# A two-layer graph network: layer 0's list unit on 40 nodes in place of 48, and another place for the last key spread

**Profiler page.** How to read it: one execution, slowest core, us unless ns; L and a number is a source line. 1 busy time by engine, 2 the same in 40 slices (tenths; PEclk the granted TensorE clock), 3 DMA queues, 4 the chain that set the end, 5 groups by cost and what they waited for, 6 DMA issues and landing times.

```text
span 3710.7 us, 72345 instructions
## 1 busy us (share of the span) xinstructions
PE 2996.9 (81%) x21820; PEld 2282.3 (62%) x22121; DVE 1826.5 (49%) x4394; ACT 779.0 (21%) x2050; POOL 2705.6 (73%) x2861
## 2 busy tenths in 40 slices
PE   5689889888988898886777878877878777778777
PEld 3556656555655666655666666656666666666666
DVE  5467667666666766763333333333333333333333
ACT  1223333233333333330111111111111111111111
POOL 6777777677776777747777777777777777777775
PEclk6699999999999999996677777777776777776777
DMA  6221222122122222212222222222222222222221
GB/s 165 76 54 53 58 56 56 50 56 57 50 56 54 56 53 57 56 43 57 54 54 53 59 53 59 53 59 56 57 59 52 60 53 59 59 53 56 56 60 48
DMA packets 144293, 216.41 MB, mean 58 GB/s; under 512 B 49238, under 2 KB 97794, under 8 KB 144076
## 3 DMA queue, kind: packets, MB, share of 16 engines
q0 software_dynamic: 91136, 186.83, 19.3%
q10 hardware_dynamic: 33900, 16.84, 1.6%
q1 hardware_dynamic: 19040, 9.93, 1.0%
HBM read 205.71 MB, written 10.89 MB: 58 GB/s over the span
## 4 chain that ended last, share of the span: by engine, by line
PE 35%; POOL 31%; issue 20%; DVE 9%; DMA 3%; DVEq 2%; ACT 0%; POOLq 0%; ACTq 0%
POOL rows L546 31%; PE bank L980 9%; PE bank L1028 8%; PE bank L1040 5%; PE bank L1063 4%; PE bank L1077 2%; DMA rows<-x,index 2%; DVE spot L1605 2%; DVE agg L1521 2%; PE bank L1016 1%; DVE rank_hot L1592 1%; DVE deg L1801 1%; DVEq L1497 1%; PE bank L1004 1%; PE bank L1227 1%
## 5 line engine op out<-in xcount | busy, mean ns | idle before, releaser
L546 POOL DMA_INDIRECT rows<-x,index x1612 | 1521.5, 944 | 530.2 <-issue 482.4
L546 POOL DMA_INDIRECT rows<-x_dram,index x1236 | 1174.8, 951 | 451.7 <-issue 353.3
L980 PE MATMUL bank<-sel,rows 128*128 128x128 f32 (+1 forms) x5696 | 966.1, 341 | 407.1 <-DMA rows<-x,index 317.7
L980 PEld LDWEIGHTS bank<-sel,rows 128*128 128x128 f32 x5696 | 923.4, 251 | 534.4 <-issue 525.2
L1448 DVE TENSOR_SCALAR type_hot<-bank,lane_f 128x512 bf16<-128x512 f32 x404 | 284.3, 746 | 779.9 <-PE bank L915 779.8
L1077 PEld LDWEIGHTS bank<-win_sb,w 128*128 128x128 f32 x3200 | 487.4, 241 | 120.3 <-issue 120.3
L567 ACT CAST index<-src_col 128x4 uint32 (+1 forms) x718 | 137.9, 193 | 1904.8 <-PE bank L980 1898.0
L1077 PE MATMUL bank<-win_sb,w 128*128 128x96 f32 x3200 | 523.0, 332 | 12.0 <-DVE y L1820 12.0
L1028 PE MATMUL bank<-early,spot 128*128 128x384 bf16 x2303 | 472.4, 329 | 0.0
L1605 DVE TENSOR_TENSOR spot<-bank,place 128x1024 bf16<-128x1024 f32 (+1 forms) x329 | 357.5, 1087 | 168.8 <-PE bank L1016 128.3
L1040 PE MATMUL bank<-unit_sel,unit_x 128*128 128x384 bf16 x1833 | 402.2, 329 | 17.0 <-issue 7.7
(11 more groups left out here) (183 smaller groups left out, 1822.6 us busy)
## 6 DMA issues: line engine op xcount, KB each, us to landing
rows<-x,index POOLq DMA_INDIRECT x1612
rows<-x_dram,index POOLq DMA_INDIRECT x1236
type_row<-type_lin SPq DMA_DIRECT2D x202, 2.0 KB
x_key<-x_dram SPq DMA_DIRECT2D x1, 3120.0 KB
x_in<-x_dram ACTq DMA_DIRECT2D x12, 256.0 KB
spot<-x_key ACTq DMA_DIRECT2D x12, 256.0 KB, 3.2
x<-y_out ACTq DMA_DIRECT2D x12, 256.0 KB, 2.6
x_in<-x ACTq DMA_DIRECT2D x12, 256.0 KB
```

The source lines that it names most:

```text
L546: gp.indirect_dma_start(rows[slot][:, i, :], None, table, bass.IndirectOffsetOnAxis(index[slot][:, i:i + 1], 0)).then_inc(rows_landed[l][s ...
L980: ins = pe.matmul(win_ps[s][:, bass.ds(firsts[i] * r, SPAN * r)], rows[slot][:, i, :], sel[s][:, i * SPAN * r:(i + 1) * SPAN * r], start=F ...
```

**Timings so far.**

- time, median of 3 (lowest to highest): 3713.63 us (3713.12 to 3714.67)
- profiled execution, its own time: 3712.59 us
- its span: 3710.7 us
- TensorE matmul busy: 2996.9 us, 81%
- GpSimd busy: 2705.6 us, 73%
- VectorE busy: 1826.5 us, 49%
- ScalarE busy: 779.0 us, 21%
- layer 0's steady stretch, 220 to 1630 us: TensorE, GpSimd, VectorE busy: 1262.6, 1018.6, 955.3 us of 1410
- granted TensorE clock, 220 to 1630 and 1690 to 3700 us: 0.97 and 0.74

**Computes.**

```python
# layer 0
out = x @ W_self_w.T + W_self_b
h = jnp.einsum('nd,rdo->rno', x, W_rel)
agg = jax.ops.segment_sum(h[edge_type, src], dst, num_segments=n)
deg = jnp.maximum(segment_sum(ones, dst), 1.0)[:, None]
x = _layernorm(x + relu(out + agg / deg))
# layer 1
W_rel = jnp.einsum('rb,bio->rio', w_comp, weight)
msg = jnp.einsum('ni,rio->nro', x, W_rel)[src, etypes] * norm
x = _layernorm(x + relu(segment_sum(msg, dst) + h_bias + x @ loop_weight))
```

**Patch.** The list unit's window has 40 nodes (`UNIT_W`), so the selection and its matmul have 320 columns, and the window copy, the last product and the addition of a unit's window cover 40 nodes. The selection's counting codes stand in a tile of their own in 5 pieces of 64. The verdict, which chooses between this path and a general one, tests that each unit's reach fits 40 nodes, with two more operations. The fourth `spread_keys` moves from the third step into the lists, after `get_list` of list 9 (the tenth) and ahead of `sum_list` of list 8.

```diff
--- before.py
+++ after.py
@@ -43,7 +43,7 @@
 BATCH = 4
 QUAD = 4
 FIRST = 3
-UNIT_W = 2 * WIDTH
+UNIT_W = 40
 LIST = 4 * P
 SPREAD = 16
 
@@ -186,8 +186,10 @@
 
         key_col = sb("key_col", [P, (quads + 1) * GROUP])
         list_start = sb("list_start", [P, lists])
-        count16 = sb("count16", [P, (UNIT_W * types0 // P) * (P + 2)], F16)
-        count_codes = count16[:, :].rearrange("p (j s) -> p j s", s=P + 2)[:, :, 0:P]
+        count16 = sb("count16", [P, P], F16)
+        code_part = UNIT_W * types0 // 5
+        count_pad = sb("count_pad", [P, 5 * (code_part + 2)], F16)
+        count_codes = count_pad[:, :].rearrange("p (j s) -> p j s", s=code_part + 2)[:, :, 0:code_part]
         place16 = sb("place16", [P, LIST], F16)
         upto16 = sb("upto16", [P, P], F16)
         ones16 = sb("ones16", [P, P], F16)
@@ -672,7 +674,7 @@
                             sc.wait_ge(prod_done[l], q)
                         windows = win_sb[:, :].rearrange("p (r s x) -> p r s x", r=r, s=QUAD)[:, :, s4, :]
                         if unit:
-                            sc.copy(windows, unit_win_ps.rearrange("p (x r) -> p r x", r=r)).then_inc(win_copied[l], 1)
+                            sc.copy(windows[:, :, 0:UNIT_W], unit_win_ps.rearrange("p (x r) -> p r x", r=r)).then_inc(win_copied[l], 1)
                             return
                         sc.copy(windows.rearrange("p r (h w) -> p r h w", h=2),
                                 win_ps[s4 % 2][:, 0:WINDOW * r].rearrange("p (h w r) -> p r h w", h=2, r=r)[:, :, :, 0:WIDTH]
@@ -1044,8 +1046,8 @@
                 def sum_lists(q, first, last, after=None):
                     for i in range(first, last):
                         get_list(q, i)
-                        if i in (2, 6):
-                            spread_keys(q, (i + 2) // QUAD)
+                        if i in (2, 6, 9):
+                            spread_keys(q, (2, 6, 9).index(i) + 1)
                         if i == last - 1 and after:
                             after()
                         if i > 0:
@@ -1059,9 +1061,10 @@
                         pe.wait_ge(win_copied[l], QUAD * (q + 1))
                         if not (known(q) and q == 0):
                             pe.wait_ge(added[l], 2 * QUAD * q)
+                    whole = 2 * QUAD * WIDTH
+                    n = whole if known(q) and q < FIRST else whole - 2 * WIDTH + UNIT_W
                     for b in range(part * r // 2, (part + 1) * r // 2):
-                        ins = pe.matmul(prod_ps[:, 0:2 * QUAD * WIDTH], weights[l][:, b, :],
-                                        win_sb[:, b * 2 * QUAD * WIDTH:(b + 1) * 2 * QUAD * WIDTH],
+                        ins = pe.matmul(prod_ps[:, 0:n], weights[l][:, b, :], win_sb[:, b * whole:b * whole + n],
                                         start=b == 0, stop=b == r - 1)
                     if part:
                         ins.then_inc(prod_done[l], 1)
@@ -1152,7 +1155,6 @@
                         if s4 == 2:
                             sums(g, 2, q, ahead[0])
                             deg_sums(q)
-                            spread_keys(q, 3)
                         if s4 == 3:
                             sum_lists(q, 9, lists)
                         if within:
@@ -1354,8 +1356,12 @@
                 ins = v.tensor_scalar(checks[:, 7 + b:8 + b], half_base[:, h:h + 1], float(NB * (b + 1)), None,
                                       ALU.is_lt)
             done(ins)
-            v.tensor_reduce(worst[:, 3:4], fall[:, 0:2 * QUAD * quads].rearrange("o (q h) -> o q h", q=quads)[:, :, 2 * QUAD - 2],
-                            AX.X, ALU.min)
+            def of_units(a, h):
+                return a[:, 0:2 * QUAD * quads].rearrange("o (q h) -> o q h", q=quads)[:, :, h]
+            ends = rank_hot[0:1, 0:2 * quads].bitcast(F32)
+            done(v.tensor_tensor(ends, of_units(half_reach, 2 * QUAD - 1), of_units(half_span, 2 * QUAD - 1), ALU.add))
+            done(v.tensor_tensor(ends, ends, of_units(fall, 2 * QUAD - 2), ALU.subtract))
+            v.tensor_reduce(worst[:, 3:4], ends, AX.X, ALU.max)
             half_size = lists // 2 * units
             over = sel[0][0:1, 0:2 * half_size]
             v.wait_ge(keys_counted, 1)
@@ -1367,7 +1373,7 @@
             v.tensor_reduce(worst[:, 4:5], over[:, 0:units], AX.X, ALU.min)
             v.tensor_reduce(worst[:, 5:6], between, AX.X, ALU.max)
             done(v.tensor_reduce(worst[:, 6:7], over[:, 2 * half_size - units:2 * half_size], AX.X, ALU.max))
-            v.tensor_scalar(checks[:, 3:4], worst[:, 3:4], -float(WIDTH), None, ALU.is_lt)
+            v.tensor_scalar(checks[:, 3:4], worst[:, 3:4], float(UNIT_W), None, ALU.is_ge)
             v.tensor_scalar(checks[:, 4:5], worst[:, 4:5], float(GE - P), None, ALU.is_lt)
             v.tensor_scalar(checks[:, 5:6], worst[:, 5:6], float(P), None, ALU.is_gt)
             v.tensor_scalar(checks[:, 6:7], worst[:, 6:7], float(P), None, ALU.is_gt)
@@ -1412,8 +1418,9 @@
                 for j in range(BATCH):
                     v.tensor_scalar(place16[:, j * P:(j + 1) * P], ones_b[:, :], float(j * P), list_rank[:, 0, 0:1],
                                     ALU.mult, ALU.add)
-                for j in range(UNIT_W * types0 // P):
-                    v.tensor_scalar(count_codes[:, j, :], iota_f[:, :], float(j * P + 1), None, ALU.add)
+                v.tensor_scalar(count16[:, :], iota_f[:, :], 1.0, None, ALU.add)
+                for j in range(5):
+                    v.tensor_scalar(count_codes[:, j, :], iota_f[:, 0:code_part], float(j * code_part + 1), None, ALU.add)
                 v.tensor_scalar(upto16[:, :], iota_f[:, :], lane_f[:, 0:1], None, ALU.is_ge)
                 v.tensor_copy(ones16[:, :], ones_b[:, :])
                 v.tensor_copy(ident16[:, :], ident[:, 0:lists])
@@ -1514,11 +1521,11 @@
 
                     v.wait_ge(prod_done[l], q + 1)
                     for h in range(2 * QUAD - (1 if unit else 0)):
-                        n = 2 if unit and h == 2 * QUAD - 2 else 1
-                        to = bass.ds(at[h], n * WIDTH)
+                        n, w = (2, UNIT_W) if unit and h == 2 * QUAD - 2 else (1, WIDTH)
+                        to = bass.ds(at[h], w)
                         if not (known(q) and q == 0 and h == 0):
                             v.wait_ge(added[l], 2 * QUAD * q + h)
-                        v.tensor_tensor(agg[:, to], agg[:, to], prod_ps[:, h * WIDTH:(h + n) * WIDTH], ALU.add
+                        v.tensor_tensor(agg[:, to], agg[:, to], prod_ps[:, h * WIDTH:h * WIDTH + w], ALU.add
                                         ).then_inc(added[l], n)
 
                 def spot_degs(q, n=2 * QUAD):
@@ -1615,7 +1622,7 @@
                         v.wait_ge(slots_copied, q + 1)
                     if i >= 2:
                         v.wait_ge(list_summed, q * (lists - 1) + i - 1)
-                    v.tensor_scalar(unit_sel[i % 2][:, :].rearrange("p (j s) -> p j s", s=P), count_codes, slot_code[:, i:i + 1], None, ALU.is_equal
+                    v.tensor_scalar(unit_sel[i % 2][:, :].rearrange("p (j s) -> p j s", s=code_part), count_codes, slot_code[:, i:i + 1], None, ALU.is_equal
                                     ).then_inc(list_selected, 1)
 
                 def fast():
```

**After the run.**

| | before | after |
|---|---|---|
| time, median (lowest to highest) | 3713.38 us (3711.68 to 3714.67, 4 runs) | 3644.32 us (3641.0 to 3645.94, 4 runs) |
| profiled execution, its own time | 3712.59 us | 3644.06 us |
| its span | 3710.7 us | 3642.3 us |
| granted TensorE clock, 220 to 1560 us | 0.97 | 0.97 |

What follows compares the result with a forecast made beforehand. TensorE's savings, 45 + 47 x 0.95 = 90 us, exceed the 63 us the gathers allow, so GpSimd becomes the pace nearly throughout. Taking 55 us plus a few from the end of layer 0: 3713.6 - 58 = 3656 us, range 3640 to 3682.

Steps and rivals of the forecast that it cites:

- TensorE paced layer 0 before, GpSimd close behind: Layer 0: TensorE falls behind in quads with node work; GpSimd, at 29.6 to 29.9 us a quad, waits for index buffers.
- The gathers allow about 63 us: Layer 0: of GpSimd's 85.0 us in 72 buffer waits, about 63 us exceed the usual 0.30 us, nearly all the change can win.
- 55 of the 63 us come: Layer 0: 55 us of GpSimd's excess waiting is won, because the longest node waits, 11.2 us, won't vanish entirely.
- A few us from a shorter lag at the end of layer 0: End of layer 0: a shorter lag was to add a few us to the 55 us won.
- The two added verdict operations: The verdict's two extra operations were to cost under 1 us.
- Narrow lists, window copy and product: TensorE, each quad: 39 list matmuls at 320 columns save about 0.8 us, window copy and product 0.15 us, over 47 quads.
- The moved spread: TensorE, node product: it no longer waits behind the spread; other work fills perhaps two thirds of 65.4 us, 45 us.
- The way to slower: TensorE, waiting for rows, gets its lower clock more often: about 0.5 us more in some 45 quads, 3736 us; slower 0.03.

**Why the prediction was right, and where it was off.**

The forecast was 58 us less, 3656 us in a range of 3640 to 3682; measured were 69 us less, 3644.3 us. The main cause: the two halves of the change take some 81 to 86 us off TensorE's own pace (34.3 us the narrow unit alone, 48.8 us the moved key spread alone), and all that GpSimd's gathers leave room for becomes time, 69 us. With two of the 24 gathers of each list quad left out, the changed kernel took 3626.1 us instead of 3645.7. A node quad is, below, a quad that also does the node work of a batch.

- *TensorE paced layer 0 before, GpSimd close behind.* Right. Leaving out one of 24 gathers a quad in the kernel before won only 4.5 us of the 47 x 1.25 = 59 us that those gathers take.
- *The gathers allow about 63 us, what GpSimd stood beyond the usual 0.30 us a gather.* Right: its last gather in layer 0 came 62.9 us earlier.
- *55 of the 63 us come, as GpSimd's longest waits, at node quads, won't vanish.* This step failed. All of it came: no wait of GpSimd for an index buffer is over 0.3 us in the steady stretch. A node quad of 34.6 us and three ordinary ones of 27.3 us now take TensorE 116.5 us, while GpSimd needs 24 x (0.946 + 0.30) = 29.9 us a quad, 119.6 us for four. The next node quad took 39.4 us, and over these eight quads, 974.15 to 1213.18 us, the two are even: 239.0 us, with no wait of TensorE for rows, against 239.2. So TensorE makes up a node quad's lag in the quads that follow, with little to spare, and the index buffers are free before GpSimd comes to them.
- *A few us from a shorter lag at the end of layer 0.* It was 8.5 us between the last gather of layer 0 and the first of layer 1, and layer 1 gave 3.0 us back. The two added verdict operations, put at under 1 us, were not timed by themselves.
- *Narrow lists, window copy and product: 0.95 us a quad, 45 us.* About a third too much: alone they won 34.3 us, 0.7 us in an ordinary quad. Three list matmuls did fall from 0.65 to 0.57 us. But in front of the last sum of a run of lists TensorE's queue now stands longer for nothing that the profile shows ("issue"), 25.1 us in place of 7.4 us from 220 to 1560 us; by the program the next group's window offsets are loaded into registers there, and that these loads set the wait was not tested. The stretch of the first five lists of a quad, which holds four sums (TensorE's timeline, before, then after), went from 1024.13 - 1017.82 = 6.31 to 985.26 - 979.12 = 6.14 us, 0.17 us less, where 4 x 0.08 = 0.32 us were due; the wait in front of its last sum grew from 0.17 to 0.30 us:

```profile
1017.82 1.46 PE L1028 MATMUL bank<-early,spot 128*128 128x384 bf16 x8
...
1023.48 0.65 PE L1040 MATMUL bank<-unit_sel,unit_x 128*128 128x384 bf16 x3 [0.17 <-issue]
```

```profile
979.12 1.46 PE L1030 MATMUL bank<-early,spot 128*128 128x384 bf16 x8
...
984.69 0.57 PE L1042 MATMUL bank<-unit_sel,unit_x 128*128 128x320 bf16 x3 [0.30 <-issue]
```

- *The moved spread: 45 us, two thirds of the 65.4 us that TensorE waited in front of the fourth spread, filled with other work.* Alone it won 48.8 us, but by another split, so that the size came out near is luck. Those waits went (60.4 us from 220 to 1560 us), but 28.1 us in 11 waits of the node product for the mean came in their place, so about 32 us of idle time were won. The rest is mostly the clock, which the forecast had not priced: in the kernel before the node product ran behind an idle stretch of 4.73 us at a granted clock of 0.50, with the change at 1.00 in the quad looked at. Over 220 to 1560 us its two parts had TensorE busy for a mean of 2.07 and 1.88 us a node quad, with the spread alone for 1.11 and 1.41 us, (0.96 + 0.47) x 11 = 15.7 us. In the kernel with both halves the first part is back at 1.98 to 2.06 us in 4 of 11 node quads.
- *The way to slower, a lower clock because TensorE waits for rows.* It came in small and cost no time that shows. TensorE waited 18.0 us for rows in 1340 us; behind six of these 14 waits (1.1 to 2.8 us long) the row sum of 16 matmuls took 2.8 to 3.7 us, where it took 1.99 to 2.05 us behind the other eight, at a granted clock of 0.50 to 0.69. Over the stretch the clock was 0.97 as before, with the moved spread alone 0.99. All the same GpSimd's last gather of layer 0 came earlier by the whole 62.9 us.

So the forecast fell 11 us short because the gathers' room was used in full and the end of layer 0 gave 8.5 us. That less TensorE time was won than forecast (81 to 86 against 90 us) did not matter, as both are above that room.

GpSimd's line of the profile shows 76% busy in that stretch (1013.5 of 1340 us) and still sets the pace, since 0.30 us between two gathers isn't counted as busy. The Trainium skill, "Perfetto Trace Analysis", section "What \"DMA-bound\" means", says that such a slice on the issuing engine is descriptor generation and not data movement; this trace agrees in that the 16 DMA engines were only 22% busy meanwhile.

**What to carry to other kernels.**

When two engines run close together, sum what the change saves on the one that paces, and cap it by what the other stood waiting beyond its usual gap between instructions; with savings above the cap all of it can come, long single waits included, if buffers let the first engine catch up, as here with 81 to 86 us saved and 63 us of room. Look at what stands behind a long wait in program order: work that doesn't need the awaited result can go ahead of it, and on TensorE it may then also run at the higher clock, unless another wait comes just ahead of it. To learn whether a second engine has become the limit, take some of its work away in both kernels: here 4.5 us before (one gather of 24) and 19.6 us after (two).

**What the runs showed of the hardware.**

- The same two 128x512 fp32 matmuls took 2.07 us behind a TensorE idle stretch of 4.73 us and 1.10 us in front of it; behind one of 2.6 to 2.9 us a second pair took 1.12 us in some node quads and 1.79 or 1.87 us in others of the same kernel.
- Behind six waits for rows of 1.1 to 2.8 us the same 16 fp32 matmuls took 2.8 to 3.7 us at a granted clock of 0.50 to 0.69; behind eight others, of 0.2 to 1.7 us, they took 1.99 to 2.05 us.
- Indirect gathers of 128 rows kept one rate in both kernels, 946 ns each and 0.30 us between, about 1.25 us where no index buffer was waited for.
- A selection of 320 instead of 384 columns on VectorE fell only from 407 to 374 ns.
